# Products of a recommendation tower moved in fewer loads, and its MLP placed later in the unit

## The edit

The steps of the middle units are put in another order: in the first tile a lookup stands ahead of each turn and no layer behind the dots; the second tile holds the split of pairs (ahead of its first turn), all layers and the scores (behind its dots). VectorE splits the pairs behind evicting the products of the first tile. In the last unit the first layer moves between the turns of the second tile. The scratch tensor has a row for each pair (n, m) and a column for each sample, so a unit's products are stored by four DMAs, one for each quadrant of partitions, and loaded by four. The last tile's stores and loads are shared by the queues of SP, ACT and POOL. The loads of W1, W2 and the biases wait for the last table.

```diff
-        yield "look up", u + 1, 0
-        yield "turn", u, j, 0
...
-        for g in range(3, BANKFULS):
+        for g in range(BANKFULS):
+            yield "look up", u + 1, g
             yield "turn", u, j, g
         yield "dots", u, j, 0
-        yield "look up", u + 1, BETWEEN[j]
+        yield "look up", u + 1, BANKFULS
         yield "dots", u, j, 1
-        for i in range(H1_CHUNKS):
-            yield "hidden", u - 1, i
     else:
+        yield "look up", u + 1, BANKFULS + 1
         yield "turn", u, j, 0
+        for g in range(1, 3):
+            yield "hidden", u - 1, 2 * g - 2
+            yield "hidden", u - 1, 2 * g - 1
+            yield "turn", u, j, g
+        for k in range(BANKFULS + 2, ONE_HOT_TABLES - 1):
+            yield "look up", u + 1, k
+        yield "turn", u, j, 3
         for i in range(H1_CHUNKS, HIDDEN):
             yield "hidden", u - 1, i
+        yield "turn", u, j, 4
+        yield "dots", u, j, 0
+        yield "look up", u + 1, ONE_HOT_TABLES - 1
+        yield "dots", u, j, 1
         yield "scores", u - 1
...
+    for g in range(BANKFULS):                     
+        if j == 1 and g == BANKFULS - 1:
+            yield "hidden", u - 1, H1_CHUNKS
+        yield "turn", u, j, g
+        if j == 1 and g < H1_CHUNKS:
+            yield "hidden", u - 1, g
...
-    products = nc.dram_tensor("products_scratch", [P, VECTORS * UNIT_GROUPS], F32).ap()
+    products = nc.dram_tensor("products_scratch", [VECTORS * VECTORS, UNIT], F32).ap()
+    products_store = products.rearrange("(n m) (s g) -> n m s g", m=VECTORS, g=UNIT_GROUPS)
+    products_diag = products[0 : PAIR_J * ROW_STEP, :].rearrange("(j k) x -> j k x", k=ROW_STEP)
...
-                sp.dma_start(products, prods[:].rearrange("p m g -> p (m g)")).then_inc(prods_stored, 16)
+                for s in range(SAMPLES_PER_GROUP):
+                    sp.dma_start(products_store[:, :, s, :], prods[quadrant(s), :, :]).then_inc(prods_stored, 16)
...
                 for part in range(PAIR_PARTS):
-                    load_pairs(sp, part, products, UNIT_GROUPS, 0, pairs_landed)
+                    load_pairs(sp, part, slice(0, UNIT), pairs_landed)
...
+            sp.wait_ge(table_landed[ONE_HOT_TABLES - 1], 16)
             sp.dma_start(w1_dense_parts[:], ...
...
-                            if u >= 1 and j == 0 and x[2] == BANKFULS - 1:
+                            if u >= 1 and j == 1 and x[2] == 0:
                                 split_pairs(u - 1)
...
-                            if u >= 1 and j == 0:
-                                split_pairs(u - 1)
                             if (u, j) in AFTER_DOTS:
                                 one_hots(*AFTER_DOTS[u, j])
                             dots_out(u, j)
+                            if u >= 1 and j == 0:
+                                split_pairs(u - 1)
```

More of the change, by code:

```diff
@@ L53 @@
 J_PER_CHUNK = PAIR_ROWS // PAIR_K
-ACT_PARTS = 6
-SPLIT_PARTS = PAIR_CHUNKS * SAMPLES_PER_GROUP
-PAIR_PARTS = SPLIT_PARTS + 1
+PAIR_PARTS = PAIR_CHUNKS + 1
+SP_PARTS, ACT_PART, POOL_PART = [0, 1], 2, 3
 HIDDEN1 = 512
@@ L100, in top1_row_order @@
     return list(range(DIM)) + list(range(DIM + PAIRS, 2 * DIM + PAIRS)) + pairs
-BETWEEN = {0: 3, 1: ONE_HOT_TABLES - 1}
 def prologue_steps():
@@ L146, in tile_steps @@
     else:
-        yield "look up", u + 1, 4
+        yield "look up", u + 1, BANKFULS + 1
         yield "turn", u, j, 0
+        for g in range(1, 3):
[5 more added lines that the diff above has]
+        yield "turn", u, j, 3
         for i in range(H1_CHUNKS, HIDDEN):
             yield "hidden", u - 1, i
-        yield "look up", u + 1, 5
@@ L152, in tile_steps @@
-        yield "turn", u, j, 1
-        yield "look up", u + 1, 6
+        yield "turn", u, j, 4
+        yield "dots", u, j, 0
+        yield "look up", u + 1, ONE_HOT_TABLES - 1
+        yield "dots", u, j, 1
         yield "scores", u - 1
[L155 to L161, removed]
@@ L162, in tile_steps @@
-        yield "dots", u, j, 1
 def last_unit_steps(j):
     u = LAST
[L168 to L181, removed]
+    for g in range(BANKFULS):
[4 more added lines that the diff above has]
+            yield "hidden", u - 1, g
@@ L182, in last_unit_steps @@
+    yield "dots", u, j, 0
+    if j == 1:
         yield "hidden", u - 1, H1_CHUNKS + 1
-        yield "dots", u, j, 1
+    yield "dots", u, j, 1
+    if j == 1:
         yield "scores", u - 1
@@ L252, in dlrm_tower @@
     w1_pairs = w1[2 * DIM :, :].rearrange("(c r) o -> r c o", r=PAIR_ROWS)
-    products = nc.dram_tensor("products_scratch", [P, VECTORS * UNIT_GROUPS], F32).ap()
[L257 to L264, removed]
+    products = nc.dram_tensor("products_scratch", [VECTORS * VECTORS, UNIT], F32).ap()
+    products_store = products.rearrange("(n m) (s g) -> n m s g", m=VECTORS, g=UNIT_GROUPS)
+    products_store_tile = products.rearrange(
+        "(n m) (j s g) -> n m j s g", m=VECTORS, j=TILES_PER_UNIT, g=GROUPS
+    )
+    products_diag = products[0 : PAIR_J * ROW_STEP, :].rearrange("(j k) x -> j k x", k=ROW_STEP)
     ctx = ExitStack()
@@ L288, in dlrm_tower @@
         prods = sb("prods", [P, VECTORS, UNIT_GROUPS])
-        prods_last = prods[:].rearrange("p m g -> p (m g)").rearrange(
-            "p (j m g) -> p j m g", j=TILES_PER_UNIT, g=GROUPS
-        )
         dense_t = sb("dense_t", [P, 2, SAMPLES_PER_GROUP, TILES_PER_UNIT, GROUPS])
@@ L358, in dlrm_tower @@
         last_landed = [sem(f"last_landed{j}") for j in range(TILES_PER_UNIT)]
+        pool_stored = sem("pool_stored")
+        pool_landed = sem("pool_landed")
         w1_landed = sem("w1_landed")
@@ L370, in dlrm_tower @@
         LOADS = 16 * PAIR_PARTS
+        STORES = 16 * SAMPLES_PER_GROUP
         def bankful(g):
@@ L392, in dlrm_tower, with load_pairs, quadrant, store_last @@
         block = ctx.enter_context(nc.Block())
[L394 to L399, removed]
+        def load_pairs(engine, part, cols, landed):
+            if part < PAIR_CHUNKS:
+                j0 = part * J_PER_CHUNK
                 j1 = min(j0 + J_PER_CHUNK, PAIR_J)
-                first += quadrant * g
-                dst = pairs_t[0 : (j1 - j0) * PAIR_K, c, first : first + g]
-                src = diag[j0:j1, 1 : PAIR_K + 1, quadrant, :]
+                dst = pairs_t[0 : (j1 - j0) * PAIR_K, part, cols]
+                src = products_diag[j0:j1, 1 : PAIR_K + 1, cols]
             else:
                 main = (PAIR_J - (PAIR_CHUNKS - 1) * J_PER_CHUNK) * PAIR_K
[L406 to L409, removed]
+                dst = pairs_t[main:PAIR_ROWS, PAIR_CHUNKS - 1, cols]
+                src = products_diag[0 : PAIR_ROWS - main, PAIR_K + 1, cols]
             engine.dma_start(dst, src).then_inc(landed, 16)
+        def quadrant(s):
+            return slice(s * QUADRANT, s * QUADRANT + VECTORS)
+        def store_last(engine, j, s, stored):
+            engine.dma_start(
+                products_store_tile[:, :, j, s, :], prods[quadrant(s), :, j * GROUPS : (j + 1) * GROUPS]
+            ).then_inc(stored, 16)
+        def load_last(engine, j, part, landed):
+            load_pairs(engine, part, slice(j * P, (j + 1) * P), landed)
+        def last_tile_stored(engine):
+            engine.wait_ge(last_stored[1], STORES - 16)
+            engine.wait_ge(pool_stored, 16)
+        def last_tile_out(engine):
+            for b in range(HALVES):
+                engine.wait_ge(dots_read[b], TILES)
         @block.gpsimd
@@ L439, in _ @@
                             ).then_inc(rows_landed[j][g], 16)
+            last_tile_out(pool)
+            pool.wait_ge(pairs_landed, LAST * LOADS)
+            store_last(pool, 1, POOL_PART, pool_stored)
+            last_tile_stored(pool)
+            pool.wait_ge(acc_read, ACC_USE["hidden", LAST - 1, H1_CHUNKS - 1] + 1)
+            load_last(pool, 1, POOL_PART, pool_landed)
         @block.sync
@@ L482, in move_unit @@
                     sp.wait_ge(pairs_landed, u * LOADS)
-                sp.dma_start(products, prods[:].rearrange("p m g -> p (m g)")).then_inc(prods_stored, 16)
+                for s in range(SAMPLES_PER_GROUP):
+                    sp.dma_start(products_store[:, :, s, :], prods[quadrant(s), :, :]).then_inc(prods_stored, 16)
                 if u + 2 < UNITS:
                     load_ids((u + 2) * ID_GROUPS + 1)
-                sp.wait_ge(prods_stored, (u + 1) * 16)
+                sp.wait_ge(prods_stored, (u + 1) * STORES)
                 if u == 0:
@@ L515, in _ @@
                 load_table(k)
-                if k == ONE_HOT_TABLES - 2:
+                if k == ONE_HOT_TABLES - 3:
                     load_ids(2)
             load_ids(3)
+            sp.wait_ge(table_landed[ONE_HOT_TABLES - 1], 16)
             sp.dma_start(
@@ L536, in _ @@
             sp.dma_start(w1_last, w1_pairs).then_inc(w1_last_landed, 16)
-            for j in range(TILES_PER_UNIT):
-                move_last(j)
+            for b in range(HALVES):
```

(32 more changed lines are left out.)

## The computation

```python
e = stack([tbl_f[ids[:, f]] for f in range(26)], axis=1)      # 2048 x 26 x 128
combined = concatenate([dense_features[:, None, :], e], axis=1)   # 2048 x 27 x 128
interactions = einsum('bnd,bmd->bnm', combined, combined)
interactions_flat = interactions[:, triu_i, triu_j]           # 351 pairs, n < m
h = concatenate([dense_features, interactions_flat, dense_features], axis=1)
h = maximum(h @ W_top1 + b_top1, 0.0)                         # 607 -> 512
h = maximum(h @ W_top2 + b_top2, 0.0)                         # 512 -> 256
y = h @ W_top3                                                # 256 -> 1
```

## Baseline

| | before |
|---|---|
| median of 3 runs | 478.48 us |
| profiled execution, time | 480.14 us |
| profiled execution, span | 478.2 us |
| granted TensorE clock, mean | 0.882 |
| PE busy | 349.9 us (73%) |
| POOL busy | 269.4 us (56%) |
| DVE busy | 219.8 us (46%) |
| ACT busy | 172.3 us (36%) |
| starts of three units' stores of products, from the chain of waits | 259.02, 312.19, 365.54 us |
| last table landed, first split of W1's lo part | 61.33, 73.41 us |
| last tile: loads of pairs begin on ACT, first layer goes on | 461.31, 469.25 us |

### Its profile

One profiled execution on the slowest core, in us unless ns is written; L12 is line 12 of the kernel. 1 busy time (PEld: TensorE's weight loads), 2 busy tenths in 40 slices (PEclk: granted clock), 3 DMA queues, 4 the chain that ended last, 5 costly groups with the idle time before them and its releaser, 6 DMA issues.

```text
span 478.2 us, 14416 instructions
## 1 busy us (share of the span) xinstructions
PE 349.9 (73%) x6232; PEld 328.1 (69%) x6232; DVE 219.8 (46%) x664; ACT 172.3 (36%) x339; POOL 269.4 (56%) x280
## 2 busy tenths in 40 slices
PE   0684388996988389874998289864989199816886
PEld 0573377995978389863898289764989199705786
DVE  1674478893365344662375244563376236301000
ACT  1444153252342324451353324451353324432512
POOL 6777777537765762777167753777267743710000
PEclk9985589997997869995999779995999789977998
DMA  6457742513313431254024422163124411232120
GB/s 168 165 183 194 191 142 65 186 57 92 95 50 115 113 82 60 52 172 107 19 84 124 133 68 62 51 179 99 30 77 151 122 49 34 57 114 88 34 55 3
DMA packets 32683, 46.90 MB, mean 98 GB/s; under 512 B 19274, under 2 KB 21962, under 8 KB 32621
## 3 DMA queue, kind: packets, MB, share of 16 engines
q1 hardware_dynamic: 23161, 28.06, 18.7%
q0 software_dynamic: 8704, 17.84, 14.7%
q10 hardware_dynamic: 756, 0.09, 0.1%
HBM read 38.88 MB, written 7.09 MB: 96 GB/s over the span
## 4 chain that ended last, share of the span: by engine, by line
PE 52%; DMA 20%; SPq 13%; ACT 5%; issue 4%; DVE 3%; ACTq 1%; DVEq 0%
SPq L410 13%; PE dots L795 11%; PE acc L761 11%; PE acc L762 10%; DMA E<-table_in 9%; PE acc L821 6%; PE acc L837 5%; DMA products_scratch<-prods 5%; DMA prods<-table_in 3%; PE acc L813 3%; DMA pairs_t<-products_scratch 3%; ACT E L594 2%; DVE one_hot L686 2%; PE turned L775 2%; PE acc L849 1%
## 5 line engine op out<-in xcount | busy, mean ns | idle before, releaser
L436 POOL DMA_INDIRECT rows<-table_in,ids_all x272 | 268.6, 987 | 151.2 <-issue 78.6
L686 DVE TENSOR_SCALAR one_hot<-ids_spread,row_number 125x256 fp32r<-125x256 int32 x624 | 190.5, 374 | 95.6 <-PE acc L762 78.4
L761 PE MATMUL acc<-one_hot,table_hi 125*128 125x256 f32 x624 | 172.3, 312 | 36.5 <-DVE one_hot L686 36.5
L762 PE MATMUL acc<-one_hot,table_lo 125*128 125x256 f32 x624 | 163.8, 297 | 0.0
L761 PEld LDWEIGHTS acc<-one_hot,table_hi 125*128 125x128 f32 x624 | 129.1, 207 | 41.5 <-issue 27.2
L762 PEld LDWEIGHTS acc<-one_hot,table_lo 125*128 125x128 f32 x624 | 129.8, 208 | 1.0 <-issue 0.9
L795 PE MATMUL dots<-E 128*27 128x27 f32 x4096 | 54.7, 202 | 83.8 <-ACT E L594 76.4
L795 PEld LDWEIGHTS dots<-E 128*27 128x27 f32 x4096 | 46.6, 113 | 93.5 <-ACT E L594 79.4
L580 ACT COPY E<-acc 128x128 f32<-128x128 f32 x144 | 46.4, 433 | 104.0 <-PE acc L762 103.7
L594 ACT COPY E<-turned 128x512 f32<-128x512 f32 (+1 forms) x80 | 80.2, 1050 | 2.1 <-PE turned L775 2.0
L775 PE MATMUL turned<-identity,rows 128*128 128x128 f32 x288 | 42.7, 279 | 3.1 <-ACT E L594 2.8
(11 more groups left out here) (38 smaller groups left out, 163.3 us busy)
## 6 DMA issues: line engine op xcount, KB each, us to landing
ids_spread<-one_hot_ids_in SPq DMA_DIRECT2D x24, 384.0 KB
products_scratch<-prods SPq DMA_DIRECT2D x7, 864.0 KB, 4.5
rows<-table_in,ids_all POOLq DMA_INDIRECT x272, 2.5
E<-table_in SPq DMA_DIRECT2D x5, 500.0 KB
pairs_t<-products_scratch SPq DMA_DIRECT2D x56, 29.2 KB
late_stages<-table_in SPq DMA_DIRECT2D x2, 625.0 KB
rows<-dense_in SPq DMA_DIRECT2D x8, 128.0 KB
products_last<-prods SPq DMA_DIRECT2D x2, 432.0 KB, 3.0
```

Source lines behind the costliest of these rows:

```text
L436: pool.indirect_dma_start(out=rows[:, j, n, :], out_offset=None, in_=tables[f], in_offset=bass.IndirectOffsetOnAxis(ap=ids_all[:, col : co ...
L686: nc.vector.tensor_scalar(one_hot[:r, i % ONE_HOT_RING, :], ids_spread[:r, n % 2, k % PER_ID_GROUP, :], row_number[:r, kind, c : c + 1], N ...
L761: nc.tensor.matmul(bank[:, :UNIT], table_hi[:r, c0 + c, :], hot, start=(c == 0), stop=False)
L762: nc.tensor.matmul(bank[:, :UNIT], table_lo[:r, c0 + c, :], hot, start=False, stop=(c == chunks_of[k] - 1)).then_inc(one_hot_used, 1)
```

## Measured

The edit saved 7.5% of the run time.

| | before | after |
|---|---|---|
| median | 478.48 us (5 runs, 477.65 to 481.64) | 443.13 us (5 runs, 442.29 to 448.94) |
| ratio, 95% interval | | 0.925 (0.921 to 0.929) |
| span of the profiled execution | 478.2 us | 447.1 us |
| PE busy, mean granted clock | 349.9 us, 0.882 | 359.3 us, 0.927 |

The kernel is 7.5% faster, 35 us, where 58 were forecast. The profiled execution of the changed kernel took 448.94 us, 6 us over its median. A second trace, of 443.9 us, stands with the experiments and carries the sums.

The account below looks back on a forecast made before the run. PE's wait for the products' round trip held each unit, with POOL's gathers (42.5 us) the next bound. From 478.5 us, 53 for six units and 6 for the last gave 419; predicted 420 us, range 409 to 441.

Parts of the forecast that it names:

- TensorE no longer waits for the products' round trip: First tile's dots in steady units: the 10.02 us idle behind the pairs' split leaves the path.
- the split and the layers some 20 us of TensorE's work later: Middle units: split and layers move behind the first tile's dots, some 20 us of PE work later.
- A unit of 44.5 us: Steady units: 44.5 us each where one took 53.3, so six units save 53 us.
- the next bound: Steady units: 34 gathers need 42.5 us of POOL; PE needs 41 us or a little less.
- its rival: Products' stores: pieces at 129 ns or more, slow issuing, store 24 us, unit 55, kernel 490; slower by over 1%: 0.04.
- The stores' small pieces: Products' stores: 2,916 pieces of 256 B take about 12 us, landing before the first tile's dots are evicted.
- The last unit 6 us shorter: Last unit: dots no longer wait and the last tile's moves are fewer, saving 6 us.
- the wait of the first layer that the forecast kept: Last unit: the first layer still waits though the dots no longer do; no size given.
- The weights' later load taken as nothing: Weights' loads, issued later: taken to change the kernel's time by nothing.

## Review

### Why the prediction was right in its direction and too high in its gain

**The main cause of the gain: TensorE no longer waits for the products' round trip. Right.** Before, the dots of each unit's first tile stood idle for 10.0 us, as the scalar engine would first split the pairs of the unit before. With the new order of steps and that split behind the dots the idle is 1.0 us. The new order and the later split by themselves, with stores and loads left as they were, took 439.4 us against 479.4, 40 us less where the whole change gained 35: they carry all of the measured gain. The new stores and loads by themselves, with the old order, took 464.9 us, and the dots still stood idle for 7.7 to 9.7 us. No run separates the later split from the moved lookups and layers. The forecast put the split and the layers some 20 us of TensorE's work later; the split came 13 us later in the unit, which was enough.

**A unit of 44.5 us. This step failed, and it is the main cause of the missing gain.** The forecast gave six units 44.5 us in place of 53.3, 53 us in all, and had only the gathers (42.5 us a unit) and TensorE's own work as the next bound. Measured between the starts of two units' stores, in a second profiled execution of the changed kernel (span 443.9 us, from which the sums here are taken), the five middle units took 50.0 us each, and the unit ahead of them saved 3 us. What was missed is a queue. SP's queue issues its stores and loads one after another, and the load of the ids from which the next one-hots are made stands behind the products' stores. The forecast priced the four stores by their pieces and by when they land. It named slow issuing only in its rival, as time that the store itself takes, and did not ask what is issued behind. The four stores take 4.4 us to issue where the one took 0.33, the new order puts the fourth lookup ahead of the dots, and so the vector engine waits 4.9 to 5.4 us and TensorE 2.7 to 3.3 us in each of the five units. With that one load moved ahead of the stores and nothing else changed, the kernel took 419.4 us in place of 444.9, its units 44.1 us. So the forecast of 420 us is the time of a kernel with that wait taken away, not of this one: there the middle units (44.1 us for 44.5) and the end (7.9 us less for 6) are near the forecast term by term, and TensorE works 40.0 of the 44.1 us. With the new order but the one old store, TensorE did not wait for one-hots in any of these units, which clears the order by itself.

The Trainium skill, "DMA: Bandwidth & Descriptors", section "Issuing engines are not separate DMA queues", calls the sequencer's time to start a DMA "usually small relative to the DMA itself". The trace differs for these four stores: from the first issue to the start of the loads, which wait for all four to land, it was 7.4 us (245.25 to 252.66), and 4.4 us of them were issuing.

**The clock. Missed with it.** After the wait the matmuls started 0.22 us apart in place of 0.11, with a granted clock of 0.50, that is at 1.2 in place of 2.4 GHz, for 6 us in the first profiled execution. TensorE's busy time was 1.9 to 3.6 us a unit more than in the kernel with that load moved ahead, where the granted clock stood at 1.00. So waits of 2.7 to 3.3 us go with units that are 5.9 us longer by the two traces (50.0 against 44.1). The first of the five units, 53.1 us, has some 4 us of another delay, whose cause is open; the other four are 5.1 us longer. By the medians it is 25.5 us in the whole kernel.

By the Trainium skill, "TensorE: Matmul & The Clock Gate", section "HAM oscillation — how this bites in real kernels", a stretch at the lower clock costs the share of it that the clock lacks. The trace agrees: the granted clocks of the five units, 0.93 to 0.97, are 3 to 7 us each at the lower clock, half of which is 1.5 to 3.5 us (an estimate from these rows), beside the 1.9 to 3.6 us more of busy time.

**The stores' small pieces. Right that they don't hurt, too high in price.** 2,916 pieces of 256 B were expected to take 12 us to land; they took 7.4. SP's transfers kept the sixteen DMA engines busy for 18.7% of 478.2 us before and 21.1% of 447.1 after, 89 and 94 us, for 14,235 more packets. The rival of pieces at 129 ns, a store of 24 us and a unit of 55 us, was refuted.

The Trainium skill, "DMA: Bandwidth & Descriptors", section "Specifications", has DMA below 512 B do a read-modify-write; no run here compares pieces of that size with larger ones at equal number, but with what they cost here it would not have changed the sum.

**The last unit 6 us shorter. Near.** From the last full store to the end it is 51.2 us in place of 60.1. The first dots there wait 1.0 us in place of 13.2, as forecast; the wait of the first layer that the forecast kept is not in the trace, and two new idle stretches of 2.6 and 2.4 us before dots have no named cause. The new order alone gives 0.8 us of the 8.9, the new stores and loads alone 3.6; only together do they give the rest. The first tile's store came 22.9 us behind the last full one before, 14.1 in the changed kernel and 15.5 by the order alone. The second tile's came after 38.8, 32.8 and 37.7 us, and from there to the end it was 21.3, 18.4 and 21.6 us.

**The weights' later load taken as nothing. Wrong by a little.** The later load was a gain: without the wait for the last table, and with one load of ids at its old place, the kernel took 449.1 us, some 4 to 6 more. The last table had landed at 61.3 us and landed at 49.1 in the changed kernel.

The sum of the terms, by the second profiled execution: five units gave 15.8 us of the 44 forecast for them and the unit ahead of them 3.2 of 8.8; the end gave 8.9 for 6 and the start 6.4 where nothing was forecast. That is 34.3 in place of 59.

### What to carry to other kernels

When one transfer is cut in several, list what the same queue issues behind them and when its reader wants it: their issuing time is added to all of that, also where the transfer itself has slack. Two halves of a change can each be a gain and have a loss together: with the four stores and the old order the ids were just as late (5.9 us of the vector engine's waiting) and TensorE did not wait for them, as it stood idle for the round trip anyway; with the new order that idle went, and the late ids came onto the path. So when a wait is taken off the path, ask of every input that is used behind it when it is issued, and behind what.

### What the runs showed of the hardware

A load on SP's queue cost some 0.7 us of issuing whether it held up to 117 runs of 256 B (thirteen in 9.64 us) or of 1 KB (four in 2.83 us). A store of 729 runs of 256 B cost 0.81 us in the median of 28 and up to 2.2 us (four in 4.49), and one of 128 rows of 6.9 KB 0.33 us. Cutting loads from thirteen to four saved 6.8 us of it, and cutting one store into four gave some 4.1 us back. A wait of TensorE of 3.7 us was followed by 6 us at a granted clock of 0.50.
